# The sync engine's weight loads wait for the first tile of x

## The edit

The sync engine waits until the first tile of x has landed before it requests block 0's gate weights. All its later requests stand behind that wait in program order. Nothing else differs.

```diff
             for t in range(TILES):
                 sp.dma_start(acc[:, t], x_tiles[t]).then_inc(x_in[t], 16)
+            sp.wait_ge(x_in[0], 16)
             sp.dma_start(w_raw[:, 0, GATE], w_all[0, :, GATE]).then_inc(gu_in[0], 16)
             sp.dma_start(w_raw[:, 0, UP], w_all[0, :, UP]).then_inc(up0_in, 16)
             load_gate_up(1)
```

## The computation

```python
def linear_dsv3(x, wq, w_scale):      # act_quant followed by its inverse leaves x as it is
    wdq = (wq.reshape(N // BS, BS, K // BS, BS) * w_scale[:, None, :, None]).reshape(N, K)
    return xdq @ wdq.T
...
xn = _layernorm(x)                    # x: 2 x 1024 x 512
q = jnp.einsum('bse,edh->bsdh', xn, Wq) + bq     # k and v likewise, 8 heads repeated 4 times
scores = jnp.einsum('bsdh,bseh->bsde', q, k) / np.float32(np.sqrt(D))
out = jnp.einsum('bsde,bseh->bsdh', jax.nn.softmax(scores, axis=-1), v)
...
g = linear_dsv3(xn, w1, w1_scale)     # 512 -> 1792
u = linear_dsv3(xn, w3, w3_scale)
y = linear_dsv3(jax.nn.silu(g) * u, w2, w2_scale)
x = x + out + y
```

## The kernel as it stood

| | |
|---|---|
| time, median of 3 runs (lowest to highest) | 85.71 us (85.63 to 85.86) |
| the profiled execution's own time | 85.71 us |
| its span on the slowest core (all cores) | 84.0 us (83.2 to 84.0) |
| PE busy (share of the span) | 78.4 us (93%) |
| DVE / ACT / POOL busy | 66.0 / 52.8 / 56.7 us |
| bytes over DMA, mean rate | 13.72 MB, 163 GB/s |
| chain that ended last, by engine | PE 87%, DMA 4%, DVE 4%, ACT 1%, issue 1% |

### One profiled run, no edit

The page is one execution under the profiler, slowest core; times in us unless marked ns, Lnnn a source line. Parts: engine busy times, 40 slices in busy tenths (PEclk is TensorE's granted clock), DMA queues, the critical chain, the costliest instruction groups (busy, mean ns, idle before and its releaser), DMA issues.

```text
span 84.0 us, 1381 instructions; the slowest of 8 cores (83.2 to 84.0 us)
## 1 busy us (share of the span) xinstructions
PE 78.4 (93%) x476; PEld 70.9 (84%) x476; DVE 66.0 (79%) x91; ACT 52.8 (63%) x112; POOL 56.7 (67%) x42
## 2 busy tenths in 40 slices
PE   4993899999999999999999999999999999999970
PEld 1341699998999999898999989898999989899860
DVE  1088999924993599999979999599999996794470
ACT  0736899894088057949394875999654796972000
POOL 6000569999999819594959869396899659985000
PEclk9999999988888888888888888888888888888887
DMA  0888999999999999999970000000000000000024
GB/s 0 293 175 288 257 328 346 328 314 341 361 327 348 333 343 330 337 370 321 279 227 26 0 0 0 0 0 8 0 0 0 0 0 0 0 0 0 8 88 162
DMA packets 5232, 13.72 MB, mean 163 GB/s; under 512 B 613, under 2 KB 874, under 8 KB 5098
## 3 DMA queue, kind: packets, MB, share of 16 engines
q1 hardware_dynamic: 5184, 13.63, 50.0%
q10 hardware_dynamic: 42, 0.01, 0.0%
HBM read 13.12 MB, written 0.52 MB: 162 GB/s over the span
## 4 chain that ended last, share of the span: by engine, by line
PE 87%; DMA 4%; DVE 4%; ACT 1%; issue 1%
PE ps_u L284 25%; PE ps_g L284 25%; PE ps_y L299 24%; DMA acc<-x 4%; PE ps_kv L246 3%; PE ps_g L246 3%; PE ps_g L269 2%; PE ps_u L269 2%; PE ps_scale L299 1%; PE ps_kv L299 1%; DVE stats L528 1%; PE ps_kv L232 1%; PE ps_y L216 1%; DVE stats L534 1%; ACT xT_hi L374 1%
## 5 line engine op out<-in xcount | busy, mean ns | idle before, releaser
L481 POOL TENSOR_TENSOR gu_lo<-w_raw,gu_hi 128x1024 fp32r<-128x1024 f32 x10 | 24.6, 2462 | 2.5 <-ACT gu_hi L388 2.5
L486 POOL TENSOR_TENSOR dn_lo<-w_raw,dn_hi 128x512 fp32r<-128x512 f32 x14 | 18.9, 1356 | 8.7 <-ACT dn_hi L405 8.7
L388 ACT CAST gu_hi<-w_raw 128x1024 fp32r<-128x1024 f32 x10 | 10.5, 1047 | 4.2 <-DVE w_raw L579 4.2
L579 DVE TENSOR_TENSOR w_raw<-w_raw,ps_scale 128x1024 f32<-128x1024 f32 x10 | 12.0, 1212 | 0.0
L416 ACT ACTIVATE gate<-ps_g 128x256 f32<-128x256 f32 x14 | 5.4, 384 | 10.1 <-PE ps_g L284 10.1
L395 ACT ACTIVATE w_raw<-w_raw,scale 128x128 f32<-128x128 f32 x36 | 11.5, 399 | 0.0
L299 PE MATMUL ps_y<-dn_hi,h_lo 128*128 128x512 f32 x26 | 11.3, 434 | 0.0
L299 PE MATMUL ps_y<-dn_hi,h_hi 128*128 128x512 f32 x26 | 11.3, 434 | 0.0
L299 PE MATMUL ps_y<-dn_lo,h_hi 128*128 128x512 f32 x26 | 11.2, 432 | 0.0
L284 PEld LDWEIGHTS ps_g<-xT_hi,gu_hi 128*128 128x128 f32 x52 | 8.8, 215 | 0.9
L504 POOL TENSOR_TENSOR gu_lo<-w_raw,gu_hi 128x512 fp32r<-128x512 f32 x7 | 8.9, 1302 | 0.7 <-ACT gu_hi L382 0.7
(11 more groups left out here) (118 smaller groups left out, 147.3 us busy)
## 6 DMA issues: line engine op xcount, KB each, us to landing
w_raw<-w_all SPq DMA_DIRECT2D x13, 512.0 KB, 15.5
w_raw<-w_all SPq DMA_DIRECT2D x16, 256.0 KB, 14.7
wq_raw<-wq SPq DMA_DIRECT2D x1, 1024.0 KB, 13.6
acc<-x SPq DMA_DIRECT2D x2, 256.0 KB, 3.5
wkv<-wkv_all SPq DMA_DIRECT2D x1, 512.0 KB, 10.6
out<-acc SPq DMA_DIRECT2D x1, 256.0 KB, 2.1
out<-acc SPq DMA_DIRECT2D x2, 128.0 KB, 1.9
touched<-w_all ACTq DMA_DIRECT2D x1, 1.0 KB, 3.4
```

What stands on the lines that cost most here:

```text
L388: nc.scalar.copy(gu_hi[:, n % GU_RING], w_raw[:, n, GATE:UP + 1]).then_inc(gu_hi_done, 1)
L481: nc.gpsimd.tensor_tensor(gu_lo[:, n % GU_RING], w_raw[:, n, GATE:UP + 1], gu_hi[:, n % GU_RING].bitcast(F32), ALU.subtract).then_inc(gu_l ...
L486: nc.gpsimd.tensor_tensor(dn_lo[:, n % DN_RING], w_raw[:, n, DOWN], dn_hi[:, n % DN_RING].bitcast(F32), ALU.subtract).then_inc(dn_lo_done, 1)
L579: nc.vector.tensor_tensor(w, w, scale_operand(scale_ps[:, n], 0, 2 * KB), ALU.mult).then_inc(gu_scaled, 1)
```

## Expected

TensorE was taken to carry the end, with the chain of waits running along it. The profiled 85.71 us before plus 0.15 us for block 0's late up weights gave 85.85 us, range 85.55 to 86.6.

## Measured

New time over old: 0.9284, so faster.

| | before | after |
|---|---|---|
| time, median of 12 executions (lowest to highest) | 85.55 us (85.38 to 86.02) | 85.44 us (79.43 to 85.83) |
| ratio after / before, with its 95% interval | | 0.9284 (0.925 to 0.9318) |
| the profiled execution's own time | 85.71 us | 79.5 us |
| its spans, by core | 83.2 to 84.0 us | 76.3 to 77.7 us |
| its mean granted TensorE clock, by core | 0.847 to 0.852 | 0.997 to 1.000 |

In ten of the twelve executions after, one or more pairs of cores (0 and 1, 2 and 3, 4 and 5, 6 and 7) ran at a mean clock of 0.85 and set the time, so the median of all hardly moves, while the ratio compares the two with every core at the full clock (79.43 and 79.5 us) with the kernel before, whose profiled execution had all cores at 0.85. Over the twelve, 34 of 48 pairs of cores kept the full clock, with a median span of 76.95 us; the cores that didn't have 83.2 us.

A forecast was written before the change was run, and what follows sets the result against it.

The forecast's parts named there:

- the up weights of the first of the 14 blocks 0.2 us late: Block 0's up weights, midway between the bounds (2.05 us fixed): landing at 9.4 us against use at 9.16 us.
- which TensorE can't win back: TensorE, dear bound: block 0's up weights land at 10.1 us, 0.95 us late, and the delay stays to the end, 86.65 us.
- The one way to a faster time that was named: Start of the chain: x lands sooner without weights behind it, up to 0.3 us shorter, 85.4 us; chance of faster 0.12.
- block 0's gate weights would be in time: Block 0's gate weights, midway: landing at 7.9 us, before VectorE uses them at 8.10 us.
- the low rate: Loads while the first weights moved: 179 GB/s, 1.46 us for each 256 KB; it may ease somewhat.
- 0.15 was forecast: Whole kernel: 0.15 us added to 85.71 us for late up weights, since the queue already runs and the rate may ease.
- The sum: Landing times of block 0's gate and up weights: request at 4.4 us, 1.3 to 2.8 us fixed, plus transfer.

## Looking back

### Why the prediction was wrong

**What it said.** TensorE carries the end and its stream takes the time it takes; the change can only make it begin later, if weights land after VectorE wants them (VectorE multiplies each weight by its scale before TensorE can use it). It forecast the up weights of the first of the 14 blocks 0.2 us late, and 85.85 us.

**The main cause of the outcome.** Weights that came late put a break into TensorE's stream where its dense stage begins, and with that break the granted clock stayed at 1.00 (2.4 GHz) to the end, where before it fell to 0.81 of that at 16.2 us on the profiled core, after TensorE had run since about 11 us without a break. From block 2 to the last matmul the profiled core took 58.22 us instead of 65.21, and the executions with every core at the full clock took 79.43 and 79.5 us, against 85.55 in the median before. That a break keeps the clock was shown on two chips that take it away from the kernel before. With the loads left as before and only a wait that gives TensorE one gap ahead of block 1, the kernel took 79.77 us, against 85.70 for the kernel before on the same chip, and every core kept the full clock. With a shorter break at the same place, on another chip, it took 79.00 us against 85.68. With the changed kernel's loads and the gap filled by eight matmuls, it took 86.95 us and every core lost the clock. A gap of 1.69 us in VectorE instead changed nothing (85.44 us, all cores at 0.85).

**The step that failed** is the assumption that TensorE's stream behind its entry has a fixed length, so that the change can only delay it, by a lateness "which TensorE can't win back". The prediction doesn't mention the clock, though the page before showed the clue: its PEclk row goes from 9 to 8 in the ninth slice and stays there. Whether it does depends on the schedule at 10 to 16 us, where the change acts. The one way to a faster time that was named, x landing sooner by up to 0.3 us, was a different one; x did land sooner (a median over the cores of 3.64 instead of 3.96 us), but on the profiled core that lead was gone by block 1. That the median of all twelve executions, 85.44 us, lies close to 85.85 is luck: it is set by the pairs of cores (0 and 1, 2 and 3, 4 and 5, 6 and 7) that still lost the clock.

**The late weights, right in kind, wrong in place and size.** It was right that block 0's gate weights would be in time. But its up weights weren't late either, on any core of the profiled execution: on the profiled core VectorE took them at 8.59 us without waiting. (In a second trace of the changed kernel, on another chip, two cores did wait for them, 0.87 and 0.98 us.) Block 1's were late: requested at 4.86 us, landed 7.10 us later, with 61 GB/s from 4.4 to 5.5 us and 76 GB/s from 7 to 9 us where 179 GB/s was taken as the low rate. VectorE waited 1.51 us, and TensorE was 0.72 us behind at block 1's end, though x had landed 0.56 us earlier than on the core profiled before; 0.15 was forecast. The sum stopped at the first two weights; the third request, of twice the size, wasn't in it.

**What the change costs at equal clock.** Cores at the full clock had a median span of 76.95 us after, and of 76.5 us for the kernel before on a chip that mostly left it at the full clock; the best executions took 79.4 to 79.5 us against 78.5 to 78.9 us. So the change by itself is about 0.5 to 0.9 us slower, on different chips and thus roughly, and its gain of 6 us is all clock.

**Why it isn't there in every execution.** The change doesn't order a break; it leaves it to when the weights land. 34 of 48 pairs of cores kept the full clock, and one pair without it is enough for 85 to 86 us. That the other 14 pairs lacked a break is likely but not shown, as both traced executions of the changed kernel had every core at the full clock. The same kernel with the old loads and a break that is ordered, 0.31 us more than the usual step while TensorE waits for its own last matmul, took 79.00 us and kept the full clock on every core of five executions, beside 85.68 us for the kernel before on that chip. A gap behind the fall, at 20 to 21 us, didn't bring the clock back (86.65 us).

**How low it fell, and how long it held.** In the trace before, the granted clock fell to 0.81 and stayed there from about 16 us to the end. The Trainium skill, page "TensorE: Matmul & The Clock Gate", in its part on the clock gate, tells of a peak-current limiter that takes a whole die to 13/16 of the clock once three of its cores run dense matmuls, and holds it while the load lasts. The level and the holding agree with that trace. Two things differ, and there the measurement decides: here the clock fell by pairs of cores, and with a break at the right place all eight cores ran dense matmuls for some 60 us at 1.00. That it is current that sets it off was not tried here.

**What stays open.** How small a break may be, and whether each core of a pair needs one: the changed kernel has cores at the full clock whose only break behind 11.5 us is 0.06 to 0.13 us, and one with none, but all these cores except one pair have a partner with a break of 0.31 us or more. No run set a smaller break alone, or a break on one core of a pair. And an unbroken stream doesn't always lose the clock: one chip held the kernel before at 0.85 in only 5 of 44 pairs of cores, two others in all 84 and in 35 of 36. Why was not found.

### What to carry to other kernels

Look for a granted clock that falls some us into a dense TensorE stage and stays low: here that fall was worth 7 us of a span of 84, about ten times what the change cost on the path ahead of it. Try a break of TensorE's stream at the entry of the stage, ahead of the fall, by a wait that the program orders (0.3 us was enough here, 0.4 us its price), not by loads that happen to be late. And look at the clock of every core in many executions, on more than one chip, before a difference is put down to the schedule: one pair at the lower clock hides it in the median.

### What was not expected of the hardware

- The granted clock goes by pairs of cores: 0 and 1, 2 and 3, 4 and 5, 6 and 7 were at 0.85 or at 1.00 together, in one and the same execution (the one exception is a core at 0.979 beside one at 1.000). In the trace of the kernel before the two cores of a pair fell within 0.25 us of each other.
- The place of the break seems to count for more than its size: the kernels that lose the clock have a step about 0.1 to 0.3 us too long too, at about 10 us, ahead of block 0's low parts (0.23 us on the profiled core before). One of 0.31 us at about 12 to 14 us kept the clock, and one that left TensorE idle for 0.58 to 0.71 us at 20 to 21.6 us didn't bring it back. No run moved a break of one size over all these places.
- At the full clock a group of 12 matmuls of 256 columns takes 1.44 us, at 0.81 it takes 1.60: a ninth more, where 1/0.81 alone would make it 23% more.
